# The seventh tap's product: from Pool's sum to two more accumulating transposes

**Profile.** One profiled execution on the slowest core, in us unless ns is written; L12 is line 12 of the kernel. 1 busy time (PEld: TensorE's weight loads), 2 busy tenths in 40 slices (PEclk: granted clock), 3 DMA queues, 4 the chain that ended last, 5 costly groups with the idle time before them and its releaser, 6 DMA issues.

```text
span 7576.7 us, 154503 instructions
## 1 busy us (share of the span) xinstructions
PE 7004.6 (92%) x47396; PEld 5172.4 (68%) x47396; DVE 6579.3 (87%) x10234; ACT 4196.5 (55%) x6689; POOL 4371.1 (58%) x3844
## 2 busy tenths in 40 slices
PE   5999889998899988999989998899998999989998
PEld 4878458783687836878368773687736877378774
DVE  7988889888898888987989879898898988989877
ACT  2546655466554665546655466554664546645466
POOL 4960579606795067950679406794067931679316
PEclk9999999999999999999999999999999999999999
DMA  2000410004100041000410004100040000400001
GB/s 93 0 5 0 127 59 0 5 0 133 53 0 5 0 139 48 0 5 8 136 42 0 5 11 139 37 0 5 17 141 29 0 5 22 141 22 0 5 14 75
DMA packets 150430, 288.28 MB, mean 38 GB/s; under 512 B 9747, under 2 KB 10774, under 8 KB 150294
## 3 DMA queue, kind: packets, MB, share of 16 engines
q1 hardware_dynamic: 144582, 275.47, 11.4%
q10 hardware_dynamic: 5712, 11.01, 0.4%
HBM read 141.22 MB, written 134.22 MB: 36 GB/s over the span
## 4 chain that ended last, share of the span: by engine, by line
PE 70%; issue 11%; DVE 10%; POOL 5%; ACT 2%; DVEq 1%; DMA 1%; POOLq 0%; ACTq 0%; SPq 0%
PE ps L1033 11%; PE ps L912 9%; PE ps L964 9%; PE ps L1015 9%; PE ps L925 9%; PE ps L954 7%; PE ps L902 3%; PE ps L941 3%; PE ps L1023 3%; POOL arena L392 2%; PE ps L1012 2%; DVE arena L831 2%; DVE stats L561 2%; DVE arena L817 2%; POOL X L386 2%
## 5 line engine op out<-in xcount | busy, mean ns | idle before, releaser
L686 DVE TENSOR_TENSOR arena<-ps,arena 128x512 f32<-128x512 f32 (+2 forms) x2176 | 2424.0, 1151 | 7.3
L392 POOL TENSOR_TENSOR arena<-arena 128x512 f32<-128x512 f32 x512 | 639.4, 1269 | 2651.1 <-DVE arena L809 2643.2
L351 POOL TENSOR_TENSOR place<-arena 128x768 f32<-128x768 f32 x1024 | 1868.9, 1825 | 348.6 <-DVE arena L686 347.2
L462 ACT COPY arena<-ps 128x1536 f32<-128x1536 f32 x512 | 734.7, 1435 | 529.0 <-PE ps L912 528.8
L1060 PE MATMUL ps<-X,place 128*128 (+1 forms) x2048 | 1006.6, 614 | 11.1 <-DVE arena L800 5.2
L1033 PE MATMUL ps<-arena 128*128 128x257 f32 x4096 | 977.7, 381 | 13.0 <-DVE arena L765 13.0
L964 PE MATMUL ps<-ident,place 128*128 128x128 f32 x6144 | 862.5, 277 | 8.4
L1015 PE MATMUL ps<-wk_parts,arena 128*128 128x256 f16 x6144 | 828.2, 275 | 0.0
L1033 PEld LDWEIGHTS ps<-arena 128*128 128x128 f32 x4096 | 736.2, 190 | 99.9 <-DVE arena L765 16.3
L912 PE MATMUL ps<-ident,xn 128*128 128x128 f32 x6144 | 783.0, 278 | 12.3 <-ACT arena L462 12.3
L912 PEld LDWEIGHTS ps<-ident,xn 128*128 128x128 f32 x6144 | 687.2, 143 | 114.1 <-issue 98.6
(11 more groups left out here) (123 smaller groups left out, 10727.3 us busy)
## 6 DMA issues: line engine op xcount, KB each, us to landing
out_dram<-X SPq DMA_DIRECT2D x256, 512.0 KB, 3.2
X<-x_in SPq DMA_DIRECT2D x235, 512.0 KB, 4.2
arena<-x_in ACTq DMA_DIRECT2D x21, 512.0 KB, 5.3
X<-arena SPq DMA_DIRECT2D x21, 512.0 KB, 4.2
place<-wqv_in SPq DMA_DIRECT2D x8, 512.0 KB, 3.6
arena<-headsel_in SPq DMA_DIRECT2D x8, 256.0 KB, 2.6
arena<-wk_in SPq DMA_DIRECT2D x1, 256.0 KB
w_s<-w1t_in SPq DMA_DIRECT2D x1, 128.0 KB
```

What stands on the lines that cost most here:

```text
L351: nc.gpsimd.tensor_tensor(sums[:, r % 2, :, :], prod[:, r % 2, 0:KW, :], prod[:, r % 2, KW:2 * KW, :], ALU.add).then_inc(sum_two, 1)
L392: nc.gpsimd.tensor_tensor(q_sb[:, par, h, :], q_sb[:, par, h, :], q_act[:, par, h, :], ALU.add).then_inc(q_ready, 1)
L686: return nc.vector.tensor_tensor(prod[:, r % 2, lo:hi, :].rearrange("p k (g c) -> p (k g) c", c=GC), ps[:, W_BANK + r % 2, GROUPS * lo:GRO ...
```

**Timings so far.**

| | before |
|---|---|
| median of 3 runs | 7579.83 us (7578.79 to 7581.11) |
| the profiled execution's own time | 7578.53 us |
| its span | 7576.7 us |
| PE busy | 7004.6 us (92%), 47396 matmuls |
| VectorE (DVE) busy | 6579.3 us (87%) |
| Pool busy | 4371.1 us (58%) |
| ScalarE (ACT) busy | 4196.5 us (55%) |
| Pool's second sum (L367) | 1024 instructions, mean 734 ns |
| mean granted TensorE clock | 0.979 |

**Reference program.**

```python
x = x + _L0_conv_ref(_gn(x), w1, b1, wd, bd, w2, b2)
# in _L0_conv_ref, with w of shape (B, G, K, K, H, W), G = 16 groups of 16 channels, K = 3
xp = jnp.pad(xr, ((0, 0), (0, 0), (0, 0), (PAD, PAD), (PAD, PAD)))
for kh in range(K):
    for kw in range(K):
        out = out + xp[:, :, :, kh:kh + H, kw:kw + W] * w[:, :, kh, kw][:, :, None, :, :]
...
x = x + _L1_conv_ref(_gn(x), Wq, bq, Wk, bk, Wv, bv)
```

**Modification.** Pool's second sum is taken out, and its first sum now signals `sum_done`. `gather_last` transposes and adds taps 6, 7 and 8 in place of 7 and 8, so a row takes 12 transposes there and in `gather` in place of 10. VectorE also waits for Pool's product of the row before the last one before it overwrites the ninth tap's weights.

```diff
                     nc.gpsimd.tensor_tensor(sums[:, r % 2, :, :], prod[:, r % 2, 0:KW, :], prod[:, r % 2, KW:2 * KW, :],
-                                            ALU.add).then_inc(sum_two, 1)
+                                            ALU.add).then_inc(sum_done, 1)
...
-                    pool.wait_ge(mult_done, ROWS * i + row + 1)
-                    pool.wait_ge(sum_two, ROWS * i + row + 1)
-                    nc.gpsimd.tensor_tensor(sums[:, r % 2, 0, :], sums[:, r % 2, 0, :], prod[:, r % 2, 2 * KW, :],
-                                            ALU.add).then_inc(sum_done, 1)
...
                     if not (first(s, 1) and r < 2):
                         dve.wait_ge(sum_done, ROWS * i + row - 1)
+                        dve.wait_ge(last_made, ROWS * i + row - 1)
...
-                        for k in (TAPS - 2, TAPS - 1):
+                        for k in range(2 * KW, TAPS):
                             ins = mm(ps[:, INV_BANK + r // 2, o:o + P], prod[:, r % 2, k, h * P:(h + 1) * P], ident[:, :],
-                                     start=(r % 2 == 0 and h == 0 and k == TAPS - 2), stop=False, is_transpose=True)
+                                     start=(r % 2 == 0 and h == 0 and k == 2 * KW), stop=False, is_transpose=True)
```

More of the change, by code:

```diff
@@ L208, in two_block_kernel @@
         mult_done = sem("mult_done")
-        sum_two = sem("sum_two")
         sum_done = sem("sum_done")
```

**Outcome.** Run time went up by 1.5%.

| | before | after |
|---|---|---|
| median | 7579.65 us | 7690.81 us (7689.85 to 7692.21) |
| ratio to before, 95% interval | | 1.0147 (1.0129 to 1.0164) |
| span of the profiled execution | 7576.7 us | 7688.3 us |
| PE busy | 7004.6 us | 7127.0 us |
| Pool busy | 4371.1 us | 3689.2 us |

The kernel became 111 us slower, 1.5%. All of it lies in the first layer's stage: in the first image, the time from the first depthwise matmul to the matmul of the next group norm grew from 416.2 to 429.9 us, and eight times that growth is 110 us.

The account below looks back on a forecast made before the run. TensorE was taken to set the pace of the tap-weighting stage: 256 x (0.88 - 0.36) = 133 us more, less about 6 us at image ends, gave 7707 us, 1.7% slower, expected between 7665 and 7765 us.

Parts of the forecast that it names:

- That TensorE sets the pace, and each transpose costs 0.11 us of it: First layer's tap-weighting stage: the chain of waits runs through TensorE alone; eight added transposes cost a block 0.88 us.
- That Pool, relieved of its sum, gives back the time that TensorE waited for it: Last row of each block: TensorE waits about 0.36 us for Pool, and all of it should be given back.
- The sum: Forecast total over 256 blocks: 0.88 us added less 0.36 returned each, 133 us more, less about 6 us: 7707 us.
- The small terms: Image ends: about 6 us saved in all, because the last row of each image is no longer waited for.
- The way to the other side: TensorE hides room for the eight transposes; blocks fall to VectorE's work, 0.5 us less each, near 7450 us; faster: chance 0.05.

**Why the prediction was right in size and wrong in its mechanism.**

**The main cause.** The kernel became 111 us slower because four of the eight added transposes of a block, those of rows 0 and 1, lie on the loop between TensorE and VectorE that sets the block: the weights of rows 0 and 1, VectorE's products of these rows, the weights of rows 2 and 3, and TensorE's work from there to the next block. With the seventh tap's transposes of rows 0 and 1 alone the kernel took 7691.3 us, as long as the changed kernel with twice as many (7690.8 us). With those of rows 2 and 3 alone it took 7582.4 us, as long as the kernel before beside it (7582.1 us). Four transposes of 0.109 us in 256 blocks are 112 us, and 111 us were measured. The four of rows 2 and 3 stand in the half in which TensorE had time to spare.

**That TensorE sets the pace, and each transpose costs 0.11 us of it.** The price of a transpose holds: six take 0.66 us on the chain of waits, and eight further ones in the changed kernel cost 216 us more. The pace was only half TensorE's. The chain ran through TensorE alone, and its records leave almost no gap before the change and none after it. But in one half of a block TensorE loads the weights of rows 2 and 3 only when VectorE has done row 1. That shows in the timeline before, where the load (L938) starts 0.13 and 0.16 us after VectorE has turned to its next instruction (L711):

```profile
258.18 0.68 DVE L711 TENSOR_TENSOR X<-ps,X 128x512 f32 x1
258.31 0.11 PEld L938 LDWEIGHTS ps<-b_parts,ones_bf 96*128 96x128 bf16 x2
...
265.02 0.21 PEld L938 LDWEIGHTS ps<-b_parts,ones_bf 96*128 96x128 bf16 x2
...
270.68 0.68 DVE L711 TENSOR_TENSOR X<-ps,X 128x512 f32 x1
270.84 0.21 PEld L938 LDWEIGHTS ps<-b_parts,ones_bf 96*128 96x128 bf16 x2
```

With the sum taken off and no transposes added it starts 0.13 us after (263.72 and 263.85 us), and there the profile names VectorE as its releaser. After the change it is 0.13 us too:

```profile
260.25 0.21 PEld L934 LDWEIGHTS ps<-b_parts,ones_bf 96*128 96x128 bf16 x2
...
266.04 0.68 DVE L707 TENSOR_TENSOR X<-ps,X 128x512 f32 x1
266.17 0.11 PEld L934 LDWEIGHTS ps<-b_parts,ones_bf 96*128 96x128 bf16 x2
...
273.32 0.21 PEld L934 LDWEIGHTS ps<-b_parts,ones_bf 96*128 96x128 bf16 x2
```

So the half in which VectorE multiplies rows 0 and 1 hardly changed, 5.82 us before (265.02 to 270.84) and 5.92 after (260.25 to 266.17), with four transposes more in it. The other half grew from 6.71 us (258.31 to 265.02) to 7.15 us (266.17 to 273.32), its four transposes in full. TensorE's own work of a block before was 13.07 - 0.87 = 12.20 us, so of 12.60 us it had about 0.40 us in the first of these halves that it could not use.

**That Pool, relieved of its sum, gives back the time that TensorE waited for it.** This is the step that failed, in the prediction's words "Pool, no longer behind, should give all of it back". With the sum taken off and no transposes added, the kernel took 7582.6 us against 7582.0 for the kernel before. In the stretch read, TensorE's wait for Pool was gone, and in its place it waited 0.33 us for VectorE's second row a little later. With the sum kept and the transposes added, it took 7692.3 us, the time of the changed kernel: TensorE came later and no longer waited for Pool, whether or not Pool had the sum. The spare time was taken up by the added transposes of rows 2 and 3, not returned by Pool.

**The sum.** 0.88 us added less 0.36 given back was forecast, 133 us; 0.87 added less about 0.40 hidden was measured, 0.47 us a block. That would be 120 us in 256 blocks alike; some 5 us of the difference to 111 lie at the ends of images (below), and the rest was not followed. The forecast of 7707 us was near 7690.8 us because the wait for Pool that it read from the chain (0.36 us) was almost as long as the spare time of that half (0.40 us). Both stood in the same half of the block, and the first only showed a part of the second. That the two sizes agreed was luck.

**The small terms.** Six microseconds were to be saved at the ends of images, as the last row no longer waits for the sum. About as much is saved, but not for that reason. From the last weights of an image to the matmul of the next group norm it took 15.2 us before in six of the eight images (14.35 in two), and 14.2 to 14.3 us after. With the sum taken off alone it took 15.1 to 15.2 us, and with the sum kept and the transposes added 14.3 to 14.7. What differs is the granted clock of TensorE during the last gathers, 0.50 (1.2 GHz) before and 1.00 (2.4 GHz) after in the first image (a stretch of each trace, columns as in the busy times above):

```profile
503.00:509.00 6.00, 4.76 (x20) 3.99 (x20) 3.39 (x6) 0.00 (x0) 3.74 (x5) 0.50 0.00 0
```

```profile
519.50:525.50 6.00, 3.04 (x24) 2.59 (x24) 4.18 (x7) 0.00 (x0) 2.72 (x3) 1.00 0.00 0
```

Why it differs is open.

**The way to the other side.** A block cut to VectorE's busy time, 0.5 us shorter, would have needed TensorE and VectorE to work side by side throughout. No run came near it. Splitting VectorE's statistics to fill its wait for weights left 7581.3 us in the kernel before and 7695.7 in the changed one, because the wait only moved to the other half of the block.

**Why the loop is 12.6 us.** In the run without sum and added transposes, TensorE starts the weights of rows 2 and 3 at 263.86 us and is at the next block's first weights up to 271.4 us. VectorE takes these up at 271.60, has multiplied two rows by 276.37, and TensorE starts the next weights of rows 2 and 3 at 276.43 us: 12.57 us round, 7.6 of it TensorE and 4.8 VectorE, the rest handing over. Pool and VectorE's statistics are not in it there. Whether the loop becomes shorter with the depthwise matmuls moved into the other half, or with more PSUM banks for the weights, was not tried.

**What to carry to other kernels.**

A wait on the busiest engine is worth what lies behind it: before counting it as a gain, ask which release would come next, since the wait may only change its name, as it did here from Pool to VectorE. Where two engines hand work to each other twice in a round, follow the round across both and cost an added instruction by the half in which it stands, not by the engine's busy share: four more transposes cost 0 us in one half and 109 us in the other. A change that takes away and adds in one go is best judged with each part alone, as a forecast can come out right for the wrong reason.

**What the runs showed of the hardware that was not expected.**

A busy share of nearly 100% left room. Before the change TensorE's records cover 100.93 of 101.20 us, eight blocks, and without sum and added transposes 99.78 us. Yet 32 further transposes of 0.109 us, 3.5 us, fit into those eight blocks when they were put where TensorE had to wait. A group's records are longer than what its instructions cost: the page gives the transposes of `gather` after the change a mean of 274 ns each, and on the chain one follows the other every 109 ns. The Trainium skill, in "TensorE: Matmul & The Clock Gate", Part 4 (PE-mode transpose), tells of about 275 ns for a 128 x 128 bf16 transpose in one kernel's context. This trace agrees with that length, here in f32, but for a stream of them the 109 ns are what counts.
